# Output projection in fp32r passes, its first group inside the attention, and MLP weight splits two steps ahead

## The chip, the cores and the metric

The kernel runs on one core of one Trainium2 chip. The metric is the device time of one execution in microseconds, as the median of several; lower is better.

## The reference

Two layers. The first is an RWKV block (time mixing with a recurrence over 100 tokens, then channel mixing) for 16 sequences x 100 tokens x 512 channels. The second is a perceiver cross-attention with an MLP, and the change lies in it. What it computes (`x` is the context of 16 x 361 x 512, `latents` the first layer's output):

```python
q = latents @ q_w + q_b
kv = concatenate([x, latents]) @ kv_w + kv_b          # k and v, 16 heads of 32
attn = softmax(where(mask, q k^T / 32, -inf))
attn_out = (attn v).reshape(b, k_len, 512)
attn_out = attn_out @ out_w + out_b + latents          # residual
out = attn_out * rsqrt(mean(attn_out^2) + 1e-6) * postnorm_w
out = gelu(out @ mlp_w1 + mlp_b1) @ mlp_w2 + mlp_b2    # 512 -> 2048 -> 512
return out + latents
```

## The kernel before

Activations are laid out with channels on the 128 partitions (CT = 4 chunks of channels) and tokens along the free axis; the 1600 tokens are four groups of GT = 400. Each engine has its own program, written out by hand; the order of an engine's instructions is the order of its code, and semaphores (`wait_ge`, `then_inc`) are all that ties engines together. `Signal.at(g, k)` is the count that stands for the k-th event of turn g.

**Exact products.** Most matrix products run as three fp32r passes, `exact` (L757 to L761): high weights x high data, low weights x high data, high weights x low data. For that each operand is split: ScalarE copies it to fp32r (the high half) and VectorE or GpSimd subtracts this from the raw values (the low half). A plain `mm` with fp32 operands is one instruction in the code and two records in the trace.

**Attention.** 64 steps M (STEPS; 16 sequences s x 4 groups of heads m), software-pipelined: TensorE does in step M the scores of M (`scores`, L1059), the transposes of the probabilities of M-1 (`turn_probs`, L1070), the value product of M-2 (`weigh_values`, L1086) and a part of the latent keys and values of later sequences (`latents`). VectorE adds the mask and takes the minimum (`least`), copies transposes and scales the output (`scale_out`); ScalarE does the exponentials (`exponent`), its transposes (`keep_probs`) and the latent splits (`split_lat`, after steps 12 and 28); GpSimd places latent keys (`place_keys`) and does the low halves of the latents. The steps 64 and 65 empty the pipeline. SyncE issues the DMAs in one queue order (L698 to L726): loads for s + 2, the output of s - 1 to `o_mid`, and at s = 15 the attention output and residual of token group 0 and three MLP weight chunks. The output weights `w_o` (1 MB, fp32) are loaded at the attention's start.

**Between attention and MLP** (from L1131 on TensorE, L1556 on ScalarE, L1983 on VectorE): TensorE multiplies the value bias with `w_o` (L1189, 16 one-column products), VectorE adds this to the output bias; `project_out(0)` (L1145) multiplies `w_o` with the attention output in plain fp32, VectorE adds bias and residual (`residual`, L1951); ScalarE squares (L1517), `mean_square` (L1152) sums over channels with a matrix of 1/512 in four fp32 products, ScalarE takes the root (L1521), VectorE inverts and scales (L1955, L1958), ScalarE and VectorE make the halves of `mid` (L1533, L1962).

**MLP.** `mlp(g, ...)` runs once for each of the four groups. In step f (0 to 17) TensorE makes hidden tile f from `mid` (12 passes) and adds tile e = f - 2 to the four output banks (12 passes). A hidden tile goes from PSUM through GELU on ScalarE (L1544), the high half on GpSimd (L1653) and the low half on VectorE (L1971) back to TensorE, in a ring of four buffers. The next group's `project_out` stands behind step 3 and its `mean_square` behind step 7. The eight MLP weight chunks (w_1 and w_2 in four parts each) are split by `high_w` on ScalarE and `low_w` on VectorE: three before the MLP (EARLY_W), the others in pairs at steps 4, 8 and 12 of the first group. SyncE's `group_io` loads the next group's inputs behind the store of the last group's output.

## Time and profile before

| | us |
|---|---|
| median of 3 runs | 1777.49 |
| lowest, highest | 1775.96, 1783.83 |
| profiled execution, its own time | 1779.4 |
| its span, first to last instruction | 1777.6 |
| TensorE busy | 1578.1 (89%) |
| VectorE busy | 1040.6 (59%) |
| ScalarE busy | 706.9 (40%) |
| GpSimd busy | 507.3 (29%) |

The mean granted TensorE clock is 0.928 of full speed. The attention's 64 steps lie between about 1078 and 1406 us, the MLP between 1443 and 1771. Engines are PE (TensorE), PEld (its weight loads), DVE (VectorE), ACT (ScalarE), POOL (GpSimd) and SP (SyncE). Busy time is counted for each engine by itself, and matmul records overlap in part; the steady distance from one pass to the next is shorter than one record.

### The profile page before, as it was taken

How to read it: one execution, taken by the hardware profiler on the slowest of the kernel's cores; microseconds unless marked ns; L12 is line 12 of the kernel's file. 1: busy time of each engine (PE TensorE's matmuls, PEld its weight loads, DVE VectorE, ACT ScalarE, POOL GpSimd, SP SyncE). 2: the span in 40 equal slices, each digit the busy share in tenths (PEclk: the TensorE clock that was granted, in tenths of full speed). 3: DMA queues.
4: the chain of work that ended last, by engine and by line, in shares of the span. 5: the costliest groups of instructions: out<-in, count | busy, mean ns of one | idle time of the engine just before them, and what ended most of it. 6: DMA issues, size and time to landing. Idle time of an engine off the chain costs nothing.

```text
span 1777.6 us, 25989 instructions
## 1 busy us (share of the span) xinstructions
PE 1578.1 (89%) x10096; PEld 1263.9 (71%) x10096; DVE 1040.6 (59%) x1788; ACT 706.9 (40%) x1486; POOL 507.3 (29%) x243
## 2 busy tenths in 40 slices
PE   4799999589888989889898879999999879999998
PEld 2678788467566656567777776676766658898998
DVE  3625545389878989656556536887788534222221
ACT  3343442323222333324424336878777523121211
POOL 0504314298767878600000011101000001111111
PEclk7697898889999999889998889999999889999999
DMA  4021210899998988611211215445334520202010
GB/s 165 19 93 38 74 64 28 255 269 277 282 279 265 272 266 268 199 60 54 93 56 38 82 52 170 123 120 119 101 104 108 215 79 1 74 1 74 0 37 19
DMA packets 133472, 217.53 MB, mean 122 GB/s; under 512 B 27120, under 2 KB 97392, under 8 KB 133360
## 3 DMA queue, kind: packets, MB, share of 16 engines
q1 hardware_dynamic: 113408, 162.88, 29.0%
q10 hardware_dynamic: 19952, 53.11, 10.5%
q8 instruction: 75, 1.23, 0.3%
q14 instruction: 37, 0.30, 0.1%
HBM read 159.08 MB, written 56.89 MB: 121 GB/s over the span
## 4 chain that ended last, share of the span: by engine, by line
PE 67%; DMA 12%; DVE 8%; issue 6%; ACT 4%; POOL 2%; SPq 0%; ACTq 0%; DVEq 0%; POOLq 0%
PE ps_all L759 17%; PE ps_all L761 15%; PE ps_all L760 15%; DMA ctx_raw<-ctxT 6%; PE ps_all L1070 3%; PE ps_all L1059 3%; DMA k_mid<-k_out 3%; PE ps_all L1145 3%; PE ps_all L1086 2%; DVE masked_s L1903 2%; PE ps_all L846 1%; PE ps_all L790 1%; DMA lat_raw<-x_mid 1%; DMA res_in<-x_mid 1%; POOL mixed_raw L1574 1%
## 5 line engine op out<-in xcount | busy, mean ns | idle before, releaser
L1617 POOL TENSOR_TENSOR ring<-ring,rec_in 128x1600 f32<-128x1600 f32 x64 | 232.1, 3628 | 73.0 <-DVE ring L1754 73.0
L1754 DVE TENSOR_TENSOR_SCAN ring<-rec_in,ps_all 128x400 f32<-128x400 f32 x256 | 238.7, 974 | 8.5
L1475 ACT ACTIVATE probs<-masked_s,row_min 100x472 f32<-100x472 f32 x256 | 174.3, 682 | 59.8 <-DVE row_min L1903 58.6
L1903 DVE CUSTOM_DVE_ANT_0 masked_s<-ps_all,mask_r 100x472 f32<-100x472 f32 x256 | 155.4, 645 | 61.4 <-PE ps_all L1059 61.4
L1744 DVE TENSOR_TENSOR ps_all<-ps_all,values 128x792 f32<-128x792 f32 x128 | 124.6, 973 | 70.6 <-ACT ps_all L1293 65.9
L1653 POOL TENSOR_TENSOR hid_hi<-hid,one 128x400 fp32r<-128x400 f32 x64 | 54.7, 854 | 354.1 <-ACT hid L1544 354.1
L1971 DVE TENSOR_TENSOR hid_lo<-hid,hid_hi 128x400 fp32r<-128x400 f32 x64 | 36.8, 575 | 200.2 <-POOL hid_hi L1653 200.2
L1544 ACT ACTIVATE hid<-ps_all,vec 128x400 f32<-128x400 f32 x64 | 38.1, 596 | 258.0 <-PE ps_all L761 258.0
L1574 POOL TENSOR_TENSOR mixed_raw<-mixed_raw,ext 128x1600 f32<-128x1600 f32 x16 | 67.7, 4264 | 205.9 <-DVE mixed_raw L1704 205.9
L1070 PE MATMUL ps_all<-heads_sb,probs 100*124 100x100 f32 x1024 | 111.8, 252 | 8.2 <-ACT pT L1481 5.8
L759 PE MATMUL ps_all<-ctx_hi,w_ck_hi 128*128 128x364 f32 x256 | 92.3, 360 | 29.7 <-ACT k_out L1324 22.5
L1070 PEld LDWEIGHTS ps_all<-heads_sb,probs 100*124 100x124 f32 x1024 | 96.9, 139 | 22.6 <-issue 12.4
L759 PE MATMUL ps_all<-mid_hi,w_hi 128*128 128x400 f32 x256 | 90.4, 353 | 12.0 <-DVE mid_lo L1962 9.3
L1624 POOL TENSOR_TENSOR kk_raw<-kk_raw 128x400 f32<-128x400 f32 x16 | 14.2, 898 | 278.4 <-ACT kk_raw L1402 278.4
L759 PE MATMUL ps_all<-w_cv_hi,ctx_hi 128*124 128x512 f32 (+1 forms) x192 | 85.0, 443 | 9.1 <-ACT v_out L1332 9.1
L759 PEld LDWEIGHTS ps_all<-ctx_hi,w_ck_hi 128*128 128x128 f32 x256 | 51.5, 201 | 52.6 <-ACT k_out L1324 32.3
L760 PE MATMUL ps_all<-mid_hi,w_lo 128*128 128x400 f32 x256 | 88.9, 347 | 0.0
L761 PE MATMUL ps_all<-mid_lo,w_hi 128*128 128x400 f32 x256 | 88.6, 346 | 0.0
L760 PE MATMUL ps_all<-ctx_hi,w_ck_lo 128*128 128x364 f32 x256 | 88.2, 345 | 0.0
L761 PE MATMUL ps_all<-ctx_lo,w_ck_hi 128*128 128x364 f32 x256 | 88.1, 344 | 0.0
L760 PE MATMUL ps_all<-hid_hi,w_lo 128*128 128x400 f32 x256 | 88.0, 344 | 0.0
L761 PE MATMUL ps_all<-hid_lo,w_hi 128*128 128x400 f32 x256 | 87.9, 343 | 0.0
(279 smaller groups left out, 3992.2 us busy)
## 6 DMA issues: line engine op xcount, KB each, us to landing
values<-rec_mid ACTq DMA_DIRECT2D x126, 400.0 KB, 7.0
rec_mid<-rec_out SPq DMA_DIRECT2D x16, 800.0 KB, 3.6
rec_in<-rec_mid SPq DMA_DIRECT2D x16, 800.0 KB, 7.9
v_mid<-v_out SPq DMA_DIRECT2D x48, 248.0 KB
val_sb<-v_mid SPq DMA_DIRECT2D x16, 744.0 KB
k_mid<-k_out SPq DMA_DIRECT2D x64, 182.0 KB, 8.0
key_sb<-k_mid SPq DMA_DIRECT2D x16, 728.0 KB, 5.6
ctx_raw<-ctxT SPq DMA_DIRECT2D x16, 722.0 KB, 16.3
```

The costliest lines, as they stand in the source:

```text
L759: mm(ps, weights[0], moving[0], start=first, stop=False)
L760: mm(ps, weights[1], moving[0], start=False, stop=False)
L761: return mm(ps, weights[0], moving[1], start=False, stop=last)
L1059: last = mm(bank[a][0:LEN, 0:KEYS], q_sb[s % 2][rows_a, m, :], key_sb[s % 2][rows_a, m, :], start=True, stop=True)
L1070: done = nc.tensor.transpose(bank[4 + a % 2][0:KT_W, k * LEN:(k + 1) * LEN], src[0:LEN, k * KT_W:(k + 1) * KT_W], ident[0:LEN, 0:LEN])
L1475: af(probs[M % 2 * 4 + a][0:LEN, 0:KEYS], masked_s[a][0:LEN, :], ACT.Exp, bias=row_min[0:LEN, M % 2, a:a + 1], scale=-1.0, accum_out=row_s ...
L1574: tt(m, m, ext[:, :, :, 1:LEN + 1], ALU.add).then_inc(mixed_ready.sem, 1)
L1617: tt(ring[U % RING], ring[U % RING], spread(rec_in[T % CT][:, 2, :], 1, 4), ALU.mult).then_inc(weighed.sem, 1)
L1653: tt(hid_hi[f % 4], hid[f % 4], one.broadcast_to([P, GT]), ALU.mult).then_inc(hid_hi_set.sem, 1)
L1744: v.tensor_tensor(product, spread(by_seq(bank[5][:, 0:GT])[:, :, 0:LEN - 1], 1, 2), values[n].rearrange("p j (b l) -> p j b l", b=GB)[:, : ...
L1754: last = v.tensor_tensor_scan(ring[U % RING][:, i, :], w, bank[i][:, 0:GT], 0.0, ALU.mult, ALU.add)
L1903: v.tensor_tensor_reduce(masked_s[a][0:LEN, :], bank[a][0:LEN, 0:KEYS], mask_r[s % 2][0:LEN, :], 1.0, MASKED, ALU.add, ALU.min, accum_out= ...
```

## The change

- The output projection runs as `exact` passes. ScalarE splits `w_o` after attention step 22, GpSimd subtracts at sequence 7; `w_o` is loaded before the attention, in the channel-mixing stage, to another place.
- The value bias is added when the attention output is split (`high_attn`, `low_attn`), so the bias product and `out_bias` are gone.
- Group 0's inputs are loaded at s = 11, split after step 56, and its projection runs in the steps 64 and 65 (`first_group`). For this group GpSimd makes the low halves.
- The residual is loaded into `mid` itself. The squares of the four chunks are added on VectorE (`fold`) and the mean takes one product.
- The MLP weight chunks from number 3 on are split one at a time, two steps before they are due.
- For the groups 1 to 3: input load at the start of the group before, splits at steps 4 and 5, projection behind step 6, squares at 7, `fold` at 8, mean behind 9, root and scaling at 10. The ring of hidden tiles has three buffers (HID).

The diff, cut to its core; the bodies of `high_w`, `high_mid`, `low_w` and `low_mid` are unchanged and only moved:

```diff
+HID = 3
...
@@ SyncE, channel-mixing stage, behind load_x3(1)
+            for n in (1, 2):
+                sp.wait_ge(cv_stored[n].sem, 16 * SEQS)
+            sp.wait_ge(ctx_full.sem, CHUNKS * SEQS)
+            sp.dma_start(w_o[2], rows(w_out)).then_inc(weights_in[2].sem, 16)
@@ SyncE, attention
-            sp.dma_start(w_o, rows(w_out)).then_inc(weights_in[2].sem, 16)
...
+                if s == SEQS - 5:
+                    sp.wait_ge(k_full.sem, CT * GROUPS)
+                    for p in range(2):
+                        sp.wait_ge(o_stored[p].sem, 16 * 5)
+                    sp.dma_start(attn_s[2], group_cols(o_mid, 0)).then_inc(attn_in.sem, 16)
+                    sp.dma_start(mid, group_cols(x_mid, 0)).then_inc(attn_in.sem, 16)
                 if s == SEQS - 1:
-                    sp.wait_ge(k_full.sem, CT * GROUPS)
                     sp.wait_ge(v_full.sem, SEQS)
                     sp.wait_ge(lat_keys.sem, SEQS)
-                    for p in range(2):
-                        sp.wait_ge(o_stored[p].sem, 16 * 7)
-                    sp.dma_start(attn, group_cols(o_mid, 0)).then_inc(attn_in.sem, 16)
-                    sp.dma_start(res_in, group_cols(x_mid, 0)).then_inc(attn_in.sem, 16)
                     for n in range(EARLY_W):
                         load_mlp_w(n)
+                    sp.wait_ge(s_full.sem, STEPS - CT)
+                    load_mlp_w(3)
...
+            sp.wait_ge(s_full.sem, STEPS)
+            load_mlp_w(4)
             store_o(SEQS - 1)
...
+            for g in range(GROUPS):
+                if g + 1 < GROUPS:
+                    sp.wait_ge(cstd_ready.sem, cstd_ready.at(g))
+                    sp.wait_ge(mid_lo_set.sem, mid_lo_set.at(g))
+                    sp.dma_start(attn_s[2], group_cols(o_mid, g + 1)).then_inc(attn_in.sem, 16)
+                    sp.dma_start(mid, group_cols(x_mid, g + 1)).then_inc(attn_in.sem, 16)
+                if g == 0:
+                    for n in range(6, 2 * W_CHUNKS):
+                        load_mlp_w(n)
+                if g > 0:
+                    sp.wait_ge(c_out.sem, 16 * g)
                 sp.dma_start(res_out, group_cols(x_mid, g)).then_inc(out_in.sem, 16)
@@ TensorE
+            def out_chunk(ps, g, ct):
+                cols = slice(ct * P, (ct + 1) * P)
+                for kt in range(CT):
+                    last = exact(ps[:, 0:GT], (w_o[0][:, kt, cols], w_o[1][:, kt, cols]), (attn_s[0][:, kt, :], attn_s[1][:, kt, :]),
+                                 kt == 0, kt == CT - 1)
+                last.then_inc(oc_full.sem, 1)
+            def mean_square(ps, g):
+                pe.wait_ge(folded.sem, folded.at(g))
+                mm(ps[:, 0:GT], mean_ones, square_sum, start=True, stop=True).then_inc(ms_full.sem, 1)
+            def first_group(cts):
+                pe.wait_ge(wo_lo.sem, wo_lo.at(0))
+                pe.wait_ge(attn_lo.sem, attn_lo.at(0))
+                for ct in cts:
+                    out_chunk(bank[ct], 0, ct)
...
+                if M > STEPS:
+                    first_group((2, 3))
                 if M > 1:
                     turn_inverse(M - 2)
...
+                if M == STEPS:
+                    first_group((0, 1))
                 if 0 < M <= STEPS:
                     pe.wait_ge(p_ready.sem, p_ready.at(M - 1))
                     turn_probs(M - 1, 2)
...
             def project_out(g):
+                pe.wait_ge(attn_lo.sem, attn_lo.at(g))
+                pe.wait_ge(cstd_ready.sem, cstd_ready.at(g - 1))
                 for ct in range(CT):
+                    if ct >= 2:
+                        pe.wait_ge(resid_ready.sem, resid_ready.at(g, ct - 1))
+                    out_chunk(bank[6 + ct % 2], g, ct)
...
@@ ScalarE
+            def high_attn(g):
+                act.wait_ge(attn_in.sem, 32 * g + 32)
+                for ct in range(CT):
+                    af(attn_s[0][:, ct, :], attn_s[2][:, ct, :], ACT.Identity, bias=vcol("v_b", ct)).then_inc(attn_hi.sem, 1)
+            def first_group(M):
+                if M == 22:
+                    high_out_w()
+                if M == STEPS - 8:
+                    high_attn(0)
+                if M == STEPS:
+                    high_w(0)
...
-                    if first and f % CT == 0:
-                        for n in (f // CT * 2, f // CT * 2 + 1):
-                            if n >= EARLY_W:
-                                high_w(n)
+                    if first and f % 2 == 1 and EARLY_W <= f // 2 + 2 < 2 * W_CHUNKS:
+                        high_w(f // 2 + 2)
...
-                    act.wait_ge(hid_lo_set.sem, hid_lo_set.at(g, max(f - 3, 0)))
+                    act.wait_ge(hid_lo_set.sem, hid_lo_set.at(g, max(f - HID + 1, 0)))
...
+            norm_c(0)
+            root_c(0, True)
+            for n in range(1, EARLY_W):
                 high_w(n)
+            high_mid(0)
@@ GpSimd
+                if s == 7:
+                    pool.wait_ge(wo_hi.sem, wo_hi.at(0))
+                    tt(w_o[1], w_o[2], w_o[0].bitcast(F32), ALU.subtract).then_inc(wo_lo.sem, 1)
+                if s == SEQS - 1:
+                    pool.wait_ge(attn_hi.sem, attn_hi.at(0))
+                    i = VECS.index("v_b") * CT
+                    tt(attn_s[2], attn_s[2], spread(vec[:, i:i + CT], 2, GT), ALU.add).then_inc(attn_biased.sem, 1)
+                    pool.wait_ge(attn_biased.sem, attn_biased.at(0))
+                    for ct in range(CT):
+                        tt(attn_s[1][:, ct, :], attn_s[2][:, ct, :], attn_s[0][:, ct, :].bitcast(F32), ALU.subtract).then_inc(attn_lo.sem, 1)
...
-                    pool.wait_ge(hid_used.sem, hid_used.at(g, max(f - 3, 0)))
+                    pool.wait_ge(hid_used.sem, hid_used.at(g, max(f - HID + 1, 0)))
@@ VectorE
+            def low_attn(g):
+                for ct in range(CT):
+                    dve.wait_ge(attn_hi.sem, attn_hi.at(g, ct + 1))
+                    v.scalar_tensor_tensor(attn_s[1][:, ct, :], attn_s[2][:, ct, :], vcol("v_b", ct), attn_s[0][:, ct, :].bitcast(F32),
+                                           ALU.add, ALU.subtract).then_inc(attn_lo.sem, 1)
+            def residual(ps, g, ct):
+                dve.wait_ge(attn_in.sem, 32 * g + 32)
+                dve.wait_ge(oc_full.sem, oc_full.at(g, ct + 1))
+                v.scalar_tensor_tensor(mid[:, ct, :], ps[:, 0:GT], vcol("out_b", ct), mid[:, ct, :], ALU.add, ALU.add).then_inc(resid_ready.sem, 1)
+            def fold(g):
+                dve.wait_ge(sq_ready.sem, sq_ready.at(g))
+                v.tensor_reduce(square_sum, square_c.rearrange("p c n -> p n c"), mybir.AxisListType.X, ALU.add).then_inc(folded.sem, 1)
...
+                if M > STEPS:
+                    first_group((2, 3))
                 if M > 1:
                     scale_out(M - 2)
...
+                    if not last_group and f == 5:
+                        low_attn(g + 1)
+                    if not last_group and f == 6:
+                        for ct in range(CT):
+                            residual(bank[6 + ct % 2], g + 1, ct)
                     if not last_group and f == 8:
-                        norm_c(g + 1)
+                        fold(g + 1)
+                    if not last_group and f == 10:
+                        invert_c(g + 1)
+                        scale_c(g + 1, range(CT))
...
             low_w(0)
+            fold(0)
+            invert_c(0)
+            scale_c(0, range(CT))
+            low_w(1)
+            low_mid(0)
+            low_w(2)
```

## Rows read from the trace of the kernel before

**Rows 1.** Stretches of MLP groups 1, 2, 4: length, busy per engine, clock, DMA share, GB/s

```profile
1442.80:1531.00 88.20, 85.58 (x426) 79.13 (x427) 30.08 (x32) 24.56 (x26) 13.66 (x16) 0.98 0.00 1
1531.00:1616.30 85.30, 83.65 (x427) 77.48 (x426) 21.07 (x31) 15.55 (x21) 13.67 (x16) 1.00 0.11 39
1701.50:1771.30 69.80, 69.78 (x384) 69.44 (x382) 11.40 (x20) 9.53 (x16) 13.67 (x16) 1.00 0.07 24
```

**Rows 2.** Chain of waits, attention's end to MLP's start: start us, us, what

```profile
1405.94 6.96 PE ps_all L1189 x32
1412.90 13.71 PE ps_all L1145 x32
1426.63 0.65 DVE mid L1951
1427.30 1.54 ACT attn L1517
1428.89 4.57 PE ps_all L1152 x8
1433.48 0.60 ACT std L1521
1434.11 2.66 DVE rstd L1955
1436.80 2.28 DVE mid L1958 x4
1439.24 1.54 ACT mid_hi L1533
1440.91 1.84 DVE mid_lo L1962
```

**Rows 3.** Timeline of TensorE, last transposes and last value product

```profile
1401.49 1.59 PE L1070 MATMUL ps_all<-heads_sb,probs 100*124 100x100 f32 x8
...
1403.91 1.56 PE L1086 MATMUL ps_all<-pT,val_sb 124*32 124x100 f32 x32 [0.66 <-ACT inv_T L1485]
```

**Rows 4.** Stretches of 1 us, the number before the DMA share is the granted clock

```profile
1400.00:1401.00 1.00, 1.00 (x24) 0.88 (x27) 0.57 (x2) 0.25 (x2) 0.00 (x0) 1.00 0.00 0
1402.00:1403.00 1.00, 1.00 (x8) 0.94 (x6) 0.23 (x1) 0.50 (x1) 0.00 (x0) 0.50 0.00 0
1445.00:1446.00 1.00, 1.00 (x5) 1.00 (x4) 0.00 (x0) 0.00 (x0) 0.00 (x0) 0.60 0.00 0
```

**Rows 5.** Chain of waits at step 12 of the first MLP group

```profile
1504.47 1.91 ACT w_hi L1527
...
1506.41 2.30 DVE w_lo L1945
```

**Rows 6.** TensorE's waits in the MLP: us in total, times, longest

```profile
PE ps_all L759 <- DVE w_lo L1945: 2.6, 1, 2.6
```

**Rows 7.** Chain of waits, the four mean products of one group, full clock

```profile
1574.11 2.69 PE ps_all L1152 x8
```

**Rows 8.** Page, costliest groups: count, busy us, mean ns of one, idle before and releaser

```profile
L1653 POOL TENSOR_TENSOR hid_hi<-hid,one 128x400 fp32r<-128x400 f32 x64 | 54.7, 854 | 354.1 <-ACT hid L1544 354.1
L1971 DVE TENSOR_TENSOR hid_lo<-hid,hid_hi 128x400 fp32r<-128x400 f32 x64 | 36.8, 575 | 200.2 <-POOL hid_hi L1653 200.2
L1544 ACT ACTIVATE hid<-ps_all,vec 128x400 f32<-128x400 f32 x64 | 38.1, 596 | 258.0 <-PE ps_all L761 258.0
```

**Rows 9.** Timeline of TensorE, scores of the attention steps 25, 26, 29 and 30

```profile
1205.22 1.05 PE L1059 MATMUL ps_all<-key_sb,q_sb 32*100 32x472 f32 x8
1210.19 1.05 PE L1059 MATMUL ps_all<-key_sb,q_sb 32*100 32x472 f32 x8
...
1225.26 1.05 PE L1059 MATMUL ps_all<-key_sb,q_sb 32*100 32x472 f32 x8
1232.06 1.05 PE L1059 MATMUL ps_all<-key_sb,q_sb 32*100 32x472 f32 x8
```

**Rows 10.** Timeline of SyncE's queue, the last value stores of the context

```profile
790.03 10.25 SPq L549 DMA_DIRECT2D v_mid<-v_out  x3
```

More of the change, by code:

```diff
@@ L181, in rwkv_perceiver @@
         rstd = sb("rstd", [P, GT])
-        q_bias, out_bias = (sb(n, [P, CT]) for n in ("q_bias", "out_bias"))
+        q_bias = sb("q_bias", [P, CT])
         phase_at = mem.word
@@ L472, in rwkv_perceiver @@
         o_stored = [sig(f"o_stored{p}") for p in range(2)]
-        mlp_w_hi, mlp_w_lo = (first.later(5, 2 * W_CHUNKS) for first in (off_hi, off_lo))
+        wo_hi, wo_lo = (first.later(5, 1) for first in (off_hi, off_lo))
+        mlp_w_hi, mlp_w_lo = (first.later(6, 2 * W_CHUNKS) for first in (off_hi, off_lo))
+        attn_hi, attn_lo = (first.later(SEQS + GROUPS, CT) for first in (h_hi_set, h_lo_set))
+        oc_full, ms_full = sig("oc_full", CT), sig("ms_full")
+        folded = ff_ready.later(CT * GROUPS, 1)
+        attn_biased = qb_ready.later(1)
         attn_in = sig("attn_in")
@@ L489, in rwkv_perceiver @@
         c_out = sig("c_out")
-        ob_full, ob_set = sig("ob_full"), sig("ob_set")
-        front_c = {("o", ct): (resid_ready, ct + 1) for ct in range(CT)} | {"ms": (cstd_ready, 1)}
-        rf = Results(nc, ctx, "rf", bank[6:8], front_c)
         block = ctx.enter_context(nc.Block())
@@ L1178, in mlp @@
                             last = exact(bank[ct][:, 0:GT], (w_2[e // CT][0][:, e % CT, cols], w_2[e // CT][1][:, e % CT, cols]),
-                                         (hid_hi[e % 4], hid_lo[e % 4]), e == 0, e == FT - 1)
+                                         (hid_hi[e % HID], hid_lo[e % HID]), e == 0, e == FT - 1)
                         last.then_inc(hid_used.sem, 1)
-                    if not last_group and f == 3:
+                    if not last_group and f == 6:
                         project_out(g + 1)
-                    if not last_group and f == 7:
-                        mean_square(g + 1)
-            i = VECS.index("v_b") * CT
-            for ct in range(CT):
-                for kt in range(CT):
-                    last = mm(bank[5][:, ct:ct + 1], w_o[:, kt, ct * P:(ct + 1) * P], vec[:, i + kt:i + kt + 1], start=kt == 0, stop=kt == CT - 1)
-            last.then_inc(ob_full.sem, 1)
-            project_out(0)
-            mean_square(0)
+                    if not last_group and f == 9:
+                        mean_square(bank[6], g + 1)
             mlp(0, True, False)
@@ L1546, in mlp @@
+                    if not last_group and f == 7:
                         norm_c(g + 1)
-                    if not last_group and f == 8:
-                        root_c(g + 1)
+                    if not last_group and f == 10:
+                        root_c(g + 1, False)
                 if not last_group:
                     high_mid(g + 1)
-            for n in range(EARLY_W):
+            norm_c(0)
+            root_c(0, True)
+            for n in range(1, EARLY_W):
                 high_w(n)
-            norm_c(0)
@@ L1940, in _ @@
                         mask_keys(s + 1)
-            def low_w(n):
-                dve.wait_ge(mlp_w_hi.sem, mlp_w_hi.at(0, n + 1))
-                v.tensor_tensor(mlp_w[n][1], mlp_w[n][2], mlp_w[n][0].bitcast(F32), ALU.subtract).then_inc(mlp_w_lo.sem, 1)
-            def residual(g):
-                dve.wait_ge(attn_in.sem, 32 * g + 32)
-                for ct in range(CT):
-                    ps = rf.take(dve, g, ("o", ct))
-                    v.scalar_tensor_tensor(mid[:, ct, :], ps[:, 0:GT], out_bias[:, ct:ct + 1], res_in[:, ct, :], ALU.add, ALU.add).then_inc(resid_ready.sem, 1)
@@ L1953, in norm_c @@
[L1953 to L1962 removed]
+                if M == STEPS:
+                    first_group((0, 1))
@@ L1964, in mlp @@
             def mlp(g, first, last_group):
                 for f in range(FT):
-                    if first and f % CT == 0:
-                        for n in (f // CT * 2, f // CT * 2 + 1):
-                            if n >= EARLY_W:
-                                low_w(n)
+                    if first and f % 2 == 1 and EARLY_W <= f // 2 + 2 < 2 * W_CHUNKS:
+                        low_w(f // 2 + 2)
                     dve.wait_ge(hid_hi_set.sem, hid_hi_set.at(g, f + 1))
-                    v.tensor_tensor(hid_lo[f % 4], hid[f % 4], hid_hi[f % 4].bitcast(F32), ALU.subtract).then_inc(hid_lo_set.sem, 1)
@@ L1972, in mlp @@
-                    if not last_group and f == 3:
-                        residual(g + 1)
+                    v.tensor_tensor(hid_lo[f % HID], hid[f % HID], hid_hi[f % HID].bitcast(F32), ALU.subtract).then_inc(hid_lo_set.sem, 1)
+                    if not last_group and f == 5:
+                        low_attn(g + 1)
+                    if not last_group and f == 6:
+                        for ct in range(CT):
+                            residual(bank[6 + ct % 2], g + 1, ct)
                     if not last_group and f == 8:
-                        norm_c(g + 1)
+                        fold(g + 1)
@@ L1976, in mlp @@
+                    if not last_group and f == 10:
+                        invert_c(g + 1)
+                        scale_c(g + 1, range(CT))
                 if not last_group:
```

138 lines of the change are left out of this document (67 added, 71 removed).

## The prediction

> **What bounds the kernel now.** I read the span by stretches of the last stage first. [rows 1] has the four groups of the MLP: the last one, which prepares nothing for a successor, keeps TensorE busy for 69.78 of its 69.80 us, so a group is 16 steps of 24 multiplications, 384 in all, at 0.182 us each. The reader is to see the other two numbers against it: 88.2 us for the first group and 85.3 us for the second (the third is like the second). The surplus of 18.4 and 15.5 us is the preparation of the next group, and it lies on TensorE's path. Then the chain of waits between attention and MLP [rows 2]: from 1405.94 to 1442.79, 36.85 us, it goes through ten pieces, of which two (the bias product, 6.96 us, and the output projection, 13.71 us) are matrix work and the others a serial hand-over between VectorE, ScalarE and TensorE. Third, TensorE's timeline of the last attention steps [rows 3], and the granted clock there [rows 4]: it is full up to 1401, and half right after, while little is left to multiply. Last, the one pause of TensorE inside the first group, with a weight split that starts only when it is due [rows 5, 6].
>
> **MLP groups.** The projection becomes 4 x 4 x 3 = 48 passes of the same kind as the MLP's, 48 x 0.182 = 8.74 us. The mean square becomes one fp32 multiplication in place of four: a quarter of 2.69 us, 0.67 us [rows 7]. A group then is 69.8 + 8.74 + 0.67 = 79.2 us. The second and third group lose 85.3 - 79.2 = 6.1 us each, 12.2 together (in these the late arrival of the group's input goes too, since its load is no longer queued behind the store of the output: what is late next is nothing, it now has four steps of 4.36 us).
> The first group loses more, since the weight splits are now spread at one in two steps: the pause [rows 6] goes. It keeps its slow start: half clock from 1442.8 to about 1445.7 [rows 4], 1.45 us. 88.2 - 79.2 - 1.45 = 7.5 us. MLP sum: 19.7 us.
> Two covers could fail. The ring of hidden tiles shrinks from four to three. A tile's chain is 0.596 + 0.854 + 0.575 = 2.03 us [rows 8], and it is wanted one and a half steps, 6.5 us, after its product; GpSimd's buffer was released before the product even began. I cost it at nothing. The other is the next group's split: behind the fifth GELU ScalarE takes four copies (2.4 us, at 0.596) and, in the first group alone, a weight split of 1.91; VectorE then 2.30 for the weights [rows 5], 0.58 for the tile and four subtractions (2.4). From the fifth product that is 0.6 + 2.4 + 1.9 + 2.3 + 0.6 + 2.4 = 10.2 us, and the projection wants it after 2.5 steps, 10.9 us. It fits by 0.7; if GpSimd's copy delays two of these by 0.85 each it is a pause of 1 us, once. In the steady groups nothing of this is close: low halves are ready 4 us early. VectorE is held in the projection until its residual adds are done, and the low tile queued behind them is wanted two steps later. ScalarE's Sqrt with two table loads, VectorE's reciprocal and four scalings were there before, two steps earlier; they still end before the step that needs the tiles behind them.
>
> **The hand-over.** I rebuilt it from row to row, from TensorE's position at 1401.49 [rows 3]. The 24 passes of chunks 0 and 1 go in there. The clock has just fallen [rows 4]; at the MLP's start it took 2.9 us of dense work to come back, so I take about 3.2 us at half rate (9 or 10 passes) and the rest at 0.182: 5.9 us (bounds 4.4 and 8.0). Then the transposes at full clock (half of 1.59, 0.8), chunks 2 and 3 (4.4), the inverse and its copy (the 0.83 between the two rows), the last value product (half of 1.56): 1414.2. VectorE: the last scaling (0.4, as from the product's end to 1405.94), the first weight split 2.3 (it stands ahead of the fold in its queue), and the fold, 1600 elements: the trace has no such reduction, so I take 1.84, the row of the same size [rows 2], between 0.9 and 3.7 (half of it and twice). To 1418.8. Mean square 0.7 to 1.1, Sqrt 0.60, reciprocal 2.66, scaling 2.28: 1425.3. The high half (1.54) runs on ScalarE beside the second weight split on VectorE (2.3), which is longer, and then the low half 1.84: 1429.4, and 0.3 for hand-overs from engine to engine, 1429.7. Against 1442.8 that is 13.1 us. What is late next is this serial chain itself, no longer a product.
> The Trainium skill, page "VectorE: DVE Perf Modes", section "Rules for kernel authors", says to expect the lowest rate for a reduction and to restructure where it is on the hot path; it is on it here, and no run shows it so far. By that rule the fold would be as in my sum, only not better.
>
> **Paid in the attention.** ScalarE gets the split of the output weights at step 22 and four biased copies of group 0 at step 56. The nearest row is a split of 1600 elements (1.5 us) that it does at step 28: the scores of step 30 start 6.80 us after those of 29, where the like steps are 4.97 apart [rows 9], so 1.83 us lost, part of it a wait for the low half. Two insertions: I take 1.5 each, 3.0 together, between 0 (ScalarE waits for VectorE in each step) and 5. GpSimd's share (2048 elements, then 1600 for the bias and 4 x 400) is 4.4 + 3.4 + 3.4 us by its 0.854 per 400 [rows 8]; step 56 starts eight steps of under 5 us ahead of 1401, so this ends some 20 us before its first use.
> The rule against this, from "SBUF — State Buffer" in the Trainium skill, "Who interferes with whom": a VectorE instruction with two SBUF inputs and a GpSimd one that reads SBUF block each other. The attention's VectorE work reads one side from PSUM, so by the rule too nothing is added there.
> SyncE: the 1 MB load of the output weights moves ahead to a place behind the last value stores, around 800 us [rows 10], with waits for work already done there; the queue then has nothing due for 40 us, so nothing. The loads of group 0 go up to step 44 (1.6 MB), and the first MLP weights no longer wait for the seventh store pair: both hidden, 0 to 1 us of delay for a key load.
>
> **Sum.** 13.1 - 3.0 = 10.1 at the hand-over, 19.7 in the MLP: 29.8 us. The profiled execution took 1779.4 us (span 1777.6 and 1.8 around it), which gives 1749.6; it stands 1.9 above the median of 1777.5, so the median should be 1747.7, say 1748.
>
> **Rivals.**
> A, half clock through the whole tail: all 48 early passes at 0.333 instead of 0.182 cost 7.3, of which 1.5 are in the sum, and after an idle stretch of some 10 us the MLP starts cold for longer, 1.5 to 3. For it: the clock is down at 1402 and stayed low until well after. Against it: the work there is now dense. Gain 30 - 8 = 22, 1756.
> B, cheaper than costed: the insertions fit in ScalarE's waits (3.0), the clock does not fall (1.5), the fold is short. 1743.
> C, the attention pays: ScalarE, GpSimd and the 1.6 MB at step 44 each lengthen several steps, 12 us in place of 3. For it only the 1.83 of [rows 9]. 1757 to 1760.
> D, slower: the ring of three decides every step. It has one place, GpSimd's wait for the tile used three steps back, and 64 steps; to eat 30 us it must hold TensorE 0.47 us in each, and at 0.65 the result is 42 - 30 = 12 us slower, 1790. It decides only once chain and release together exceed 6.5 us, against 2.03 [rows 8].
> That the change does not do what it says would be TensorE as idle as before while the early projection waits for its split; the margin of some 20 us speaks against it, and it would end near C.
>
> **Chances.** Forecast 64, A 17, B 11, C 5, D 3 in 100. The range 1742 to 1758 takes in B and A and leaves C's end and D out. About 0.5% (9 us) is what a measurement tells from no change, so faster means below 1768.6: 0.94; within 0.5%: 0.03; slower 0.03.
>
> **What would show it.** Right: MLP groups of about 81, 79, 79 and 70 us; no TensorE wait for a weight split; the first MLP product some 28 us after the last transposes that stand at 1401.49 before, not 41; two attention steps 1 to 2 us longer. Wrong: a group above 81 us with waits for hid_lo or attn_lo, clock 0.5 for more than 4 us after 1402, or a step in the attention that grew everywhere.

## The result, and the profile after

| kernel | median us (lowest to highest) | ratio to before, 95% interval |
|---|---|---|
| before | 1780.66 (1775.96 to 1785.36) | |
| changed | 1760.2 (1757.39 to 1762.01) | 0.9886 [0.9859, 0.9914] |

The change makes the kernel 1.1% faster, some 20 us. The forecast was 1748 with a range of 1742 to 1758: sign right, size wrong. Two later comparisons give 0.9913 and 0.9906. Some 3 us of the miss are the baseline (the first three runs gave 1777.5, with a fourth it is 1780.7); the rest is a gain of 29.8 that came out as 16 to 20, by the medians of the three comparisons.

The stretches of the profiled runs, cut at the first scores, the last scores, the first MLP product and the group boundaries:

| us | before | changed | difference | forecast |
|---|---|---|---|---|
| up to the first scores | 1078.6 | 1084.4 | +5.8 | 0 |
| attention, first to last scores | 315.3 | 319.8 | +4.5 | +3.0 |
| last scores to first MLP product | 48.9 | 37.1 | -11.9 | -13.1 |
| MLP groups | 88.1, 85.3, 85.3, 69.9 | 81.9, 79.5, 79.5, 70.0 | -17.6 | -19.7 |
| span | 1777.6 | 1758.4 | -19.2 | -29.8 |

The rows above are one trace of each kernel. The first two move from trace to trace of the same code, as the experiments show.

The page of the changed kernel, span and engines:

```profile
span 1758.4 us, 26024 instructions
PE 1556.6 (89%) x10104; PEld 1266.4 (72%) x10104; DVE 1061.8 (60%) x1803; ACT 716.8 (41%) x1503; POOL 522.9 (30%) x249
```

The MLP's four groups in stretches (the columns of [rows 1]), and TensorE's waits in them (those of [rows 6]):

```profile
1441.20:1527.00 85.80, 85.74 (x457) 84.74 (x458) 41.34 (x42) 28.44 (x32) 19.04 (x17) 0.98 0.16 57
1527.00:1606.00 79.00, 79.00 (x433) 78.68 (x432) 25.98 (x35) 17.63 (x25) 13.36 (x16) 1.00 0.12 40
...
1685.00:1752.00 67.00, 67.00 (x368) 66.70 (x366) 9.21 (x16) 8.93 (x15) 13.58 (x16) 1.00 0.08 25
```
```profile
PE ps_all L785 <- DVE mid_lo L2014: 9.6, 1, 9.6
```

The dots stand for the third group, which is like the second. TensorE is full in every group, and its one wait is the one for the first `mid`. Neither a weight split nor a hidden tile holds it: the ring of three costs nothing.

The chain of waits from the last scores on; it answers to [rows 2]. L785 to L787 are the fp32r passes, L1986 the low half of a weight chunk, L2001 `fold`, L1152 the mean product:

```profile
1404.16 1.09 PE ps_all L1085 x8
...
1411.47 1.49 PE ps_all L1112 x32
1412.96 0.63 PE ps_all L785
...
1417.61 0.19 PE ps_all L786
1417.98 0.69 PE ps_all L1096 x8
...
1423.60 0.93 PE ps_all L1112 x32
1424.55 0.26 DVE o_T L1982
1424.81 2.20 DVE w_lo L1986
1427.01 2.78 DVE attn_raw L2001
1429.92 1.69 PE ps_all L1152 x2
1431.63 0.60 ACT std L1531
1432.26 2.66 DVE rstd L2005
1434.95 2.27 DVE mid L2010 x4
1437.22 2.20 DVE w_lo L1986
1439.42 1.75 DVE mid_lo L2014
1441.21 0.70 PE ps_all L785
```

The bias product and the plain projection are gone. The 48 early passes lie between 1412.9 and 1423.2, and behind them everything is serial, VectorE above all. Two weight splits (2.20 each) stand on this chain.

The granted clock over the early passes (stretches, as in [rows 4]):

```profile
1411.40:1414.00 2.60, 2.60 (x37) 2.30 (x37) 1.17 (x5) 0.96 (x1) 0.00 (x0) 0.53 0.00 0
1414.00:1423.00 9.00, 9.00 (x55) 8.83 (x53) 1.90 (x3) 0.90 (x2) 0.00 (x0) 1.00 0.01 2
1429.00:1441.00 12.00, 1.67 (x2) 0.50 (x2) 9.48 (x8) 5.73 (x4) 0.00 (x0) 0.50 0.22 82
```

It is half (1.2 GHz) until 1414 and full (2.4 GHz) for nearly all early passes, so rival A is out. In the serial stretch it falls to half again, and the mean product and the first MLP passes pay for that.

Last, the timeline at attention step 23, where the `w_o` split went in. Columns: start, duration, engine, line, operation, output and inputs, in brackets the idle time before it and who ended that:

```profile
1202.00 1.90 ACT L1547 ACTIVATE w_o_hi__235<-w_o_raw__236 128x2048 fp32r<-128x2048 f32 x1
1203.97 4.58 POOL L1701 TENSOR_TENSOR w_o_lo__234<-w_o_raw__236,w_o_hi__235 128x2048 fp32r<-128x2048 f32 x1 [0.92 <-ACT w_o_hi__235 L1547]
1204.42 0.88 PE L1096 MATMUL ps_all<-heads_sb,probs 100*124 100x100 f32 x8 [1.82 <-ACT pT L1517]
1206.88 0.54 PE L786 MATMUL ps_all<-lat_hi,w_kk_lo 128*128 128x400 f32 x1
1207.21 0.54 PE L787 MATMUL ps_all<-lat_lo,w_kk_hi 128*128 128x400 f32 x1
1207.48 1.16 DVE L1958 COPY inv_b<-row_inv 100x128 f32<-100x128 f32 x1
...
1214.46 0.23 DVE L1958 COPY inv_b<-row_inv 100x128 f32<-100x128 f32 x1
```

Three things follow from one insertion. TensorE stands 1.82 us for the transposes that ScalarE delayed. The passes after it then come 0.33 us apart instead of 0.18: here the pause was followed by half clock. And VectorE's little copy, 0.23 us in other steps, takes 1.16 and ends at 1208.64, where GpSimd's subtraction ends (1208.55). This step takes 8.26 us against 4.91 for its like before. The Trainium skill ("SBUF — State Buffer", "Who interferes with whom") names copies among the VectorE operations that can take the ports it shares with GpSimd, whereupon one of the two engines blocks; the trace agrees, with 1.16 against 0.23.

Which of the three costs time can be read from other traces of the same code. The same step in the kernel of the run `e3_wo_at_attention`:

```profile
1204.23 0.88 PE L1093 MATMUL ps_all<-heads_sb,probs 100*124 100x100 f32 x8 [1.81 <-ACT pT L1514]
1206.14 0.34 PE L783 MATMUL ps_all<-lat_hi,w_kk_lo 128*128 128x400 f32 x1
1206.33 0.34 PE L784 MATMUL ps_all<-lat_lo,w_kk_hi 128*128 128x400 f32 x1
1207.28 1.17 DVE L1955 COPY inv_b<-row_inv 100x128 f32<-100x128 f32 x1
```

Pause and held copy are the same, but the passes come 0.19 us apart, and the step takes 6.70 us: 1.8 over its like, which is the pause alone. So the held copy costs no time here, and half clock costs 1.6. Of nine traces with the splits in one piece, the clock fell in this step in four (8.3 us) and stayed full in five (6.7), after the same pause of 1.81 us. Behind the second insertion, step 57, the pause is 1.63 us; there it fell in three (8.3 to 8.4) and stayed full in six (6.8). What decides whether it falls is not shown. The step after the first insertion is 0.5 shorter each time. The two insertions thus cost 3.1 us in a trace where the clock stays full, 4.7 where it falls once (as here) and 6.3 where it falls twice.

### The profile page after: what moved, and what is told of

Same layout as the page of the kernel before. It is cut to its first block, busy times and chain, and to the rows that moved or that the text cites. A ratio compares the mean times of both kernels' runs of the same rounds, so it can differ in the third digit from the quotient of the medians.

```text
span 1758.4 us, 26024 instructions
## 1 busy us (share of the span) xinstructions
PE 1556.6 (89%) x10104; PEld 1266.4 (72%) x10104; DVE 1061.8 (60%) x1803; ACT 716.8 (41%) x1503; POOL 522.9 (30%) x249
## 3 DMA queue, kind: packets, MB, share of 16 engines
q1 hardware_dynamic: 113408, 162.88, 30.1%
## 4 chain that ended last, share of the span: by engine, by line
PE 63%; DMA 10%; issue 10%; DVE 8%; ACT 4%; POOL 3%; SPq 2%; ACTq 0%; DVEq 0%; POOLq 0%
PE ps_all L785 17%; PE ps_all L786 16%; PE ps_all L787 16%; DMA k_mid<-k_out 6%; PE ps_all L1096 3%; DMA ctx_raw<-ctxT 3%; PE ps_all L1085 3%; PE ps_all L1112 2%; DVE masked_s L1968 2%; SPq L547 1%; POOL mixed_raw L1629 1%; DMA lat_raw<-x_mid 1%; ACT probs L1511 1%; PE ps_all L872 1%; DVE pT L1973 1%
## 5 line engine op out<-in xcount | busy, mean ns | idle before, releaser
L1718 POOL TENSOR_TENSOR hid_r<-hid,one 128x400 fp32r<-128x400 f32 x64 | 59.1, 925 | 304.3 <-ACT hid L1598 304.3
L2054 DVE TENSOR_TENSOR hid_r<-hid,hid_r 128x400 fp32r<-128x400 f32 x64 | 37.8, 593 | 171.1 <-POOL hid_r L1718 171.1
L785 PE MATMUL ps_all<-ctx_hi,w_ck_hi 128*128 128x364 f32 x256 | 94.9, 371 | 31.3 <-ACT k_out L1360 24.5
L1096 PEld LDWEIGHTS ps_all<-heads_sb,probs 100*124 100x124 f32 x1024 | 97.1, 140 | 25.4 <-issue 14.6
L785 PE MATMUL ps_all<-mid_hi,w_hi 128*128 128x400 f32 x256 | 90.2, 353 | 9.6 <-DVE mid_lo L2014 9.6
L785 PEld LDWEIGHTS ps_all<-ctx_hi,w_ck_hi 128*128 128x128 f32 x256 | 53.3, 208 | 54.3 <-ACT k_out L1360 35.1
L785 PE MATMUL ps_all<-w_cv_hi,ctx_hi 128*124 128x512 f32 (+1 forms) x192 | 84.3, 439 | 8.5 <-ACT v_out L1368 8.5
L787 PE MATMUL ps_all<-ctx_lo,w_ck_hi 128*128 128x364 f32 x256 | 89.8, 351 | 0.0
L787 PE MATMUL ps_all<-mid_lo,w_hi 128*128 128x400 f32 x256 | 88.6, 346 | 0.0
L786 PE MATMUL ps_all<-hid_r,w_lo 128*128 128x400 f32 x256 | 88.4, 345 | 0.0
L787 PE MATMUL ps_all<-hid_r,w_hi 128*128 128x400 f32 x256 | 88.0, 344 | 0.0
```

The lines of the kernel that those rows point to most:

```text
L785: mm(ps, weights[0], moving[0], start=first, stop=False)
L786: mm(ps, weights[1], moving[0], start=False, stop=False)
L787: return mm(ps, weights[0], moving[1], start=False, stop=last)
L1096: done = nc.tensor.transpose(bank[4 + a % 2][0:KT_W, k * LEN:(k + 1) * LEN], src[0:LEN, k * KT_W:(k + 1) * KT_W], ident[0:LEN, 0:LEN])
L1718: tt(hid_hi[f % HID], hid[f % HID], one.broadcast_to([P, GT]), ALU.mult).then_inc(hid_hi_set.sem, 1)
```

## The experiments

Each ratio is to the kernel before, run on the same chip. "From the start" is the span from the first scores to the end, which leaves out what lies ahead of the attention: 699.0 us before, 674.0 in the changed kernel.

**Both kernels again.** No edit.

> The kernel before once more, for its trace. In the two traces so far the changed kernel starts its first attention step 5.8 us later than the kernel before (1084.4 against 1078.6), and the distance grows in the stage of the recurrence and the context products (from 0.4 us at 413 to 5 us at 680), whose code is the same in both. Theory 'scatter': this stage, fed by DMA, ends some us earlier or later from execution to execution; then this trace can start its attention anywhere between about 1076 and 1086. Theory 'layout or early load': the change itself (tiles shifted by 32 bytes, the output weights' load in the channel-mixing stage) costs it; then this trace starts it at 1078.6 within 1 us.

> The changed kernel once more, timed. Scatter: the start of the first attention step moves by some us against 1084.4, while the stretch from there to the end (674.0 us) stays within 1 us; ratio 0.985 to 0.990. Layout or early load: the start stays at 1084.4 within 1 us.

Before: span 1784.4, from the start 699.3. Changed: 1762.46 us, 0.9913 [0.9884, 0.9941], from the start 674.3. So in these two pairs of traces the time from the attention on repeats within 0.3 us (-25.0 both times), while the time ahead of it does not: the kernel before starts its scores at 1078.6 in one trace and 1085.1 in the other. The 5.8 us of the first table can thus be scatter. A third trace of the changed kernel, `e9_after`, has 680.5 from the start instead of 674: its steps 13, 29 and 57 are 6.1 us longer together. The medians differ by 16 to 20 us, these stretches by 25, 25 and 19: something is lost ahead of the attention or in some executions within it, and a few traces can't say how much.

**The load of `w_o` back at the attention's start.**

```diff
-            sp.dma_start(w_o[2], rows(w_out))   # behind load_x3(1)
+            sp.dma_start(w_o[2], rows(w_out))   # behind the first load_values
```

> The changed kernel with the load of the output weights put back to the attention's start. If the early load costs what happens between 800 and 849 us (the distance of the two traces grew by 1.5 us there), that stretch is 1.5 us shorter and the time 1 to 1.5 us lower, less what the load costs in the first attention steps (0 to 1 us). If the load is hidden in both places, the time is that of the changed kernel within 1 us, and the stretch between the two stores keeps its length.

1760.51 us, 0.9895 [0.9863, 0.9926]; first scores at 1084.9, from the start 673.7. No cost of the early load shows, within the 2 to 3 us that these few runs can tell.

**The splits inside the attention in quarters**, each in a step of its own, at 21, 22, 25, 26 and 56 to 59; GpSimd's shares likewise:

```diff
-                if M == 22:
-                    high_out_w()
-                if M == STEPS - 8:
-                    high_attn(0)
+                if M in (21, 22, 25, 26):
+                    high_out_w((21, 22, 25, 26).index(M))
+                if STEPS - 8 <= M < STEPS - 4:
+                    high_attn(0, (M - STEPS + 8,))
```

> The changed kernel with ScalarE's split of the output weights in four pieces (steps 21, 22, 25, 26), its split of group 0 in four pieces (steps 56 to 59), and GpSimd's low halves in pieces as well. My theory: the 1.9 us in one piece let TensorE pause for 1.8 us, the clock fell to half for the rest of the step, and a VectorE copy with its input in SBUF was held to the end of GpSimd's 4.6 us instruction; the two insertions cost 3.4 and 1.8 us. In pieces of 0.5 us they fit in ScalarE's waits of 0.65 and 0.35 us per step: scores 0 to 63 take 316 us instead of 319.8, 3 to 4.5 us gained. Rival: ScalarE's work is paid wherever it stands; then the 64 steps still take 318.5 to 320.

1765.26 us, 0.9933 [0.9907, 0.996]: no gain in the time. The trace shows why that is not the whole answer. The steps with an insertion, and the shorter one behind the first, now lose some 1.4 us together, against 4.7 before. But the attention took 322.4 us, 2.3 more than in the trace beside it, and not the 316 expected, since two old steps behind `split_lat` (13 and 29) took 9.7 and 8.7 us here. Over all traces they take from 5.9 to 9.8 and from 5.9 to 11.2. ScalarE's row for `split_lat` ahead of step 13, in the changed kernel's first trace and in its third (`e9_after`):

```profile
1150.53 1.54 ACT L1408 ACTIVATE lat_hi<-lat_raw 128x1600 fp32r<-128x1600 f32 x1 [0.53 <-DMA lat_raw<-x_mid]
1153.41 1.54 ACT L1408 ACTIVATE lat_hi<-lat_raw 128x1600 fp32r<-128x1600 f32 x1 [2.23 <-DMA lat_raw<-x_mid]
```

ScalarE waits for the load of the latents, 0 to 2.2 us by trace. TensorE then stands 0.7 to 3.1 us, and in some traces half clock follows here too. These are the 6.55 and 9.77 us of step 13 in the two traces. Why the load lands late in some executions is open.

**VectorE's order at the hand-over**: `fold` first, both weight splits out of the chain's way.

```diff
-            low_w(0)
             fold(0)
+            low_w(0)
             invert_c(0)
             scale_c(0, range(CT))
-            low_w(1)
             low_mid(0)
+            low_w(1)
             low_w(2)
```

> The changed kernel with VectorE's queue at the hand-over in another order: the fold before the first weight split, the low half of mid before the second one. By the chain of waits the fold then starts when the squares are ready (1425.4 instead of 1426.9) and the low half when the high half is (0.6 us earlier): the first MLP product starts 2.1 us earlier, counted from the scores of step 63 (37.05 us now). Rival: the weights' low halves become the last thing TensorE waits for, and the start moves by less than 0.5 us.

The hand-over is 35.07 us, 2.0 shorter. The median of 1760.11 is within the noise of the changed kernel's. The two splits on the chain were 4.4; the gain is 2.0, since without them the chain goes through the squares (1.55) and the high half of `mid` (1.54) on ScalarE, which the splits had covered for the most part.

**First group's projection behind the attention's last step.**

```diff
@@ TensorE and VectorE, M = STEPS and STEPS + 1
-                    first_group((0, 1))
-                    first_group((2, 3))
@@ behind o_done
+            first_group(range(CT))
```

> The changed kernel with group 0's projection behind the attention's last step instead of inside steps 64 and 65; splits and loads stay where they are. My theory: the 48 passes are in series with the last transposes and the last value product in both places, and being inside only hides the copies between them (about 2 us) and keeps the clock up; so 2 to 5 us longer from the scores of step 63 to the first MLP product. Rival, the forecast's view, that the projection left the path with its 13.7 us: then 9 us or more longer.

1762.3 us, 0.9904 [0.9868, 0.994]; the hand-over 38.36 us, 1.3 longer. Its chain:

```profile
1413.05 0.27 DVE o_T L1979
1413.37 0.45 PE ps_all L785
...
1422.23 0.20 PE ps_all L787
1422.52 0.63 DVE mid L1994
```

The attention itself now ends at 1413, and the 48 passes run in one piece at full clock, 9.1 us; the early ones took 10.0 with the last transposes between them. To have them inside the attention buys 1.3 of the 11.9 us, less than the 2 to 5 expected. The other 10.6 are the bias product that is gone (6.96) and a cheaper projection (9.1 against 13.71), less some 1 us that the rest of the chain lost.

**Weight splits in pairs again**, at the steps 4, 8 and 12.

```diff
-                    if first and f % 2 == 1 and EARLY_W <= f // 2 + 2 < 2 * W_CHUNKS:
-                        high_w(f // 2 + 2)
+                    if first and f % CT == 0:
+                        for n in (f // CT * 2, f // CT * 2 + 1):
+                            if n >= EARLY_W:
+                                high_w(n)
```

> The changed kernel with the MLP weight splits from number 3 on in pairs again, when they are due (steps 4, 8 and 12). The pause of 2.8 us at step 12 comes back, and one at step 8 that the mean products covered before, 2 to 2.5 us: first MLP group 4 to 6 us longer than its 81.9. Rival: the group's other work has moved enough for the splits to be hidden in pairs too: under 1 us.

1773.84 us, 0.9965 [0.9943, 0.9987]. The first group takes 94.6 us instead of 81.9. TensorE's waits in the first two groups, two stretches, and the chain just before:

```profile
PE ps_all L785 <- DVE w_lo L1988: 8.2, 2, 4.2
```
```profile
1480.00:1500.00 20.00, 15.95 (x73) 15.55 (x72) 9.16 (x6) 6.81 (x6) 2.01 (x3) 0.83 0.00 0
1500.00:1520.00 20.00, 15.81 (x77) 15.14 (x76) 11.54 (x11) 8.54 (x8) 3.11 (x4) 0.91 0.00 1
```
```profile
1483.80 1.54 ACT square_c L1526
1485.34 1.80 ACT w_hi L1537
1487.16 2.30 DVE w_lo L1988
```

With the new order of the MLP a pair of splits queues behind the next group's squares. Two pauses of 4.1 and the half clock behind them (8.2 us of pause, and 4 to 5 of slow passes) make up 12.7 us, where 4 to 6 were expected. Without the one-at-a-time splits group 1 would be 6.5 us slower than before, not 6.2 faster: they are worth 12.7 us there, not the 2.6 of the old pause in [rows 6].

**Projection in plain fp32**, the low halves left out of the product (16 products with the high halves alone).

```diff
-                    last = exact(ps[:, 0:GT], (w_o[0]..., w_o[1]...), (attn_s[0]..., attn_s[1]...), ...)
+                    last = mm(ps[:, 0:GT], w_o[0]....bitcast(F32), attn_s[0]....bitcast(F32), ...)
```

> The changed kernel with the projection in plain fp32 again (16 products of the high halves; the low halves are left out of the product). 16 x 0.672 = 10.75 us against 48 x 0.183 = 8.8: the second and third MLP group 2.0 us longer each, the first 2.0, the hand-over 2 to 4. In all 8 to 10 us. Rival: the passes' gain is taken back by what their splits cost elsewhere, which stays here; then this shows under 5 us.

1769.12 us, 0.9937 [0.9915, 0.996]. Groups of 84.3, 81.5, 81.5 us, hand-over 39.1: 2.0 us more for each projection (2.4 in the first group). The chain shows both halves of the early one:

```profile
1417.13 5.88 PE ps_all L1145 x16
...
1423.69 5.40 PE ps_all L1145 x16
```

5.40 us for 8 products at full clock is 0.675 each, against 0.549 for three passes. 16 x 0.126 = 2.0: the difference the groups show.

**Where the tiles lie.** `out_bias` took 8 words (32 bytes of each partition) ahead of nearly all tiles. The change removes it, so nearly every later tile moves down by 32 bytes, from a multiple of 64 to halfway between two (a few small tiles go the other way, and those that the change lays at fixed places, `w_o` and what follows it there, stay on multiples). Five kernels test that; the edit is one line in each:

```diff
 # changed kernel, and best version: 8 unused words where out_bias lay
         q_bias = sb("q_bias", [P, CT])
+        mem.word += 8
 # before, out_bias put at the end of the memory
-        q_bias, out_bias = (sb(n, [P, CT]) for n in ("q_bias", "out_bias"))
+        q_bias = sb("q_bias", [P, CT])
+        mem.at(MEM_WORDS - 8)
+        out_bias = sb("out_bias", [P, CT])
+        mem.at(phase_at)
 # before, with 8 or 16 unused words behind both
+        mem.word += 8     # or 16
```

> The changed kernel, timed in five rounds beside the next three. In two traces each, what lies behind the start of the attention is 25.0 us shorter than in the kernel before (674.0 and 674.3 against 699.0 and 699.3), but the medians differ by 16 to 20 us only. So 5 to 9 us are lost ahead of the attention, on average, in code that is the same. Ratio 0.988 to 0.991 again, if that is steady.

> The changed kernel with 8 unused words where the output bias lay, so that every tile behind it has its old address again. Theory 'layout': the shift by 32 bytes of all tiles slows the stages ahead of the attention (their DMA-fed part above all); then this is 5 to 9 us faster than the changed kernel as it is, near 1754. Rival 'scatter': the early stages end some us earlier or later from run to run whatever the layout (the kernel before itself had 1078.6 and 1085.1 us); then it is within 3 us of the changed kernel.

> The kernel before with the output bias moved to the end of the memory, so that all its tiles lie 32 bytes lower, as in the changed kernel; nothing else differs. Layout: 5 to 9 us slower than the kernel before. Scatter: within 3 us of it.

> The kernel before with 8 unused words (32 bytes a partition) put behind the two bias tiles, ahead of every later tile, and nothing else changed. In the kernel before the later tiles begin at multiples of 64 bytes. Theory S (what counts is that they stand 32 bytes off such a multiple): as slow as the kernel before with its tiles 32 bytes lower, 1.003 of the kernel before, some 5 us, nearly all of it ahead of the attention. Theory T (the tiles' place relative to some fixed place, so that lower costs and higher need not): 1.000, or below it. Theory N (no effect of the address, the earlier 0.3% came by chance): 1.000 within 0.1%.

> The same with 16 unused words (64 bytes a partition): the later tiles are moved, and begin at multiples of 64 bytes again. Theory S: 1.000 of the kernel before, within 0.1%, while the one with 8 words is at 1.003. Theory T (any move of the tiles changes the time): as far from 1.000 as the one with 8 words. Theory N: 1.000 for both.

| kernel | later tiles | ratio to before, 95% interval |
|---|---|---|
| changed | halfway | 0.9906 [0.9885, 0.9927] |
| changed, 8 words | multiple of 64 | 0.9878 [0.9856, 0.9901] |
| before, 32 bytes lower | halfway | 1.0031 [1.0012, 1.005] |
| before, 32 bytes higher | halfway | 1.0029 [1.0009, 1.0049] |
| before, 64 bytes higher | multiple of 64 | 1.0003 [0.9984, 1.0021] |

That the place of the tiles costs 0.3%, some 5 us, is shown: the kernel before is slower by that with its tiles 32 bytes lower and with them 32 higher, and the changed kernel is 5.7 us faster with them back up by 32. So it is not the direction of the shift. That the place halfway between multiples of 64 is what costs is likely and not proven: 64 higher gives no difference to the kernel before, but its interval overlaps that of 32 higher (medians 1782.9 and 1784.1).

What carries the loss is not shown. DMA queue q1, at the same number of packets, is busy for 30.1% in the changed kernel and 29.6% in the one with the 8 words. In the kernel before the share does not follow the place: 29.0 and 29.2% as it is, 29.4 and 29.5% lower and higher by 32, but 29.4% higher by 64 too. Where the 5 us fall is not settled either; the traces with tiles on the multiple (five, three of them of the kernel before) and without (twelve) differ in three places. The first scores start at 1081.8 against 1084.6 on the mean, with a scatter of 3 to the side in single traces. The steps 13 and 29, which wait for the latents' load, take 12.7 us together against 14.6. And a steady MLP group takes 79.3 us in both kernels with the 8 words and 79.5 in the others with this MLP, some 0.7 over all four; TensorE waits for nothing there, so transfers alone are not the whole of it.

**All that helped, together**: the 8 words, quarters, VectorE's order, and `fold` as two additions.

```diff
-                v.tensor_reduce(square_sum, square_c.rearrange("p c n -> p n c"), ..., ALU.add)
+                v.tensor_tensor(square_c[:, 0:2, :], square_c[:, 0:2, :], square_c[:, 2:4, :], ALU.add)
+                v.tensor_tensor(square_sum, square_c[:, 0, :], square_c[:, 1, :], ALU.add)
```

> The changed kernel with the 8 words back, the splits in the attention in four pieces (the inserted steps then cost 1.3 us together instead of 5.2 in the traces so far), the new order at the hand-over (2.0 us), and the fold as two additions of contiguous tiles (800 and 400 elements, 1.0 + 0.6 us by the durations of such instructions, against 2.85 for the reduction: 1.2 us). From the first scores to the end 674.0 - 3.9 - 2.0 - 1.2 = 667 us, apart from the steps 13 and 29, which move by 3 us each from run to run. If the layout costs nothing, the time is 1753 to 1758; if it does, 1747 to 1752.

> The best version so far (splits in quarters inside the attention, the low halves behind the inverse, the fold as two additions) without its 8 unused words: its tiles stand 32 bytes off a multiple of 64 again, as in the changed kernel. Theory S: 0.3% slower than with the words, 0.985 of the kernel before against 0.982, about 1752 against 1746.7 us, and the stretch from the attention's start on unchanged at some 666 us. Theory N: 0.982, 1747 us.

With the 8 words 1746.74 us (1745.24 to 1750.27), 0.982 [0.98, 0.9841]: the best version, 32 us under the kernel before and some 15 under the changed one. Without them 1753.34 us, 0.9849 [0.983, 0.9868]: the 0.3% again, though here the two intervals touch. My expectation that nothing changes from the attention's start on failed: 670.6 us against 665.9. One step behind `split_lat` (29) took 11.2 us against 5.9, more than the whole difference: ScalarE waited 2.1 us for the latents' load, TensorE stood 3.0 us, and half clock followed. Chance or address can't be told from one trace.

The best version's chain at the hand-over (33.4 us):

```profile
1417.59 1.54 ACT square_c L1527
1419.16 1.00 DVE square_c L2004
1420.19 0.57 DVE attn_raw L2006
1420.77 2.20 DVE w_lo L1989
1422.96 2.57 DVE rstd L2010
1425.56 2.28 DVE mid L2015 x4
1427.87 1.54 ACT mid_hi L1544
1429.44 1.83 DVE mid_lo L2019
```

The fold takes 1.6 us instead of 2.8, the weight split lies beside the mean and the root (2.3 us of other engines), and no step with an insertion is above 5.5 us. Of the four parts only the 8 words showed a gain in the time by themselves; the quarters and the order did not, and the new `fold` was not timed alone.

## Why the prediction was wrong, step by step

**The step that failed: "so nothing" for what lies ahead of the attention.** The sum has terms for the hand-over, the insertions and the MLP, and leaves all other code at its old time. I priced the one edit ahead of the attention, the load of `w_o`, and no cost of it shows. I did not price the removal of `out_bias` from the memory. It moves nearly every later tile by 32 bytes, which costs 0.3%, about 5 us: shown on the kernel before (1.0031 and 1.0029) and put back by 8 words (0.9906 to 0.9878). No row of the trace before could have shown it, but the diff did: that the addresses change could be read there, and I gave them neither a price nor a place in the range. How the loss divides between the time ahead of the attention and what follows, and what carries it, stays open.

**Mis-sized terms**, 4.8 us more by the first pair of traces:
- The two insertions: 3.0 predicted, 4.7 measured, 3.1 to 6.3 by trace. What was not in the sum is the half clock that follows TensorE's pause in some executions, 1.6 us each time; with the clock full the 3.0 hold. That they do is in part luck: the row they rest on, 1.83 us lost behind `split_lat` [rows 9], has in it a wait of 0.79 for the latents' load, where the prediction speaks of a wait for the low half. Where it is missing (`e1_before_again`), the step takes 5.85 us, only 0.9 over its like. "The attention's VectorE work reads one side from PSUM, so by the rule too nothing is added there" was wrong on its fact: the copy of the inverse reads and writes SBUF, and GpSimd holds it; but this cost no time. GpSimd's own times were right (4.4 and 6.8 predicted, 4.58 and 6.89 measured).
- The hand-over: 28.2 us from the reference point predicted (1401.49 to 1429.7). Measured on the same scale, by the last scores, it ends at 1430.9. The early passes were cheaper (24 of them 4.9 us, 5.9 predicted, as only the first few ran at half clock). The fold was dearer: 2.85 us against the 1.84 of an elementwise instruction on as many elements, inside my bound of 3.7. The mean product took 1.7 against 0.7 to 1.1, as the clock was half again.
- The MLP: -17.6 against -19.7. The steady groups are 79.5 against 79.2 and lose 5.8 each against 6.1. The first loses 6.2 against 7.5 and stands 2.4 above the steady ones, not 1.45: its first ten passes, at half clock, cost 1.6 of that, and the rest is not explained.

With 5 for the address, of which some 0.7 is in the MLP's 2.1 already, these make an estimate of 9 of the 29.8, which leaves 20 to 21; the medians give 16 to 20.

**What was right.** The mechanism of the main parts: full TensorE in the MLP, no wait of TensorE for a split, no cost for the ring of three (D), early passes mostly at full clock (against A), and a hand-over bound by VectorE's serial work. One reason was too small: I had the MLP's gain in group 1 from the pause that could be seen, and the pairs showed that the new order would have made a far bigger one, which the spread splits prevent.

**The range.** It reached 1758, from the costs on the list. A shift of the addresses was on no list, nor was a clock that falls in one execution and not in the next, and the baseline itself moved by 3 us.

## What to carry to other kernels

When a diff adds or removes a small tile, look at what it does to the addresses behind it, and put them back on their old step (0.3% here) before comparing anything else. An insertion into a full pipeline costs the pause that it makes, and in some executions half clock behind it: cut it into pieces shorter than the slack of a step (4.7 us became 1.4 in the traces). Look at several traces of one kernel before you price a single step: here the same step takes 6.7 or 8.3 us. And when a chain turns serial, put on its engine only what the chain needs next; other work goes where it waits for another engine.

## What the runs showed of the hardware

- With nearly all tiles 32 bytes off a multiple of 64, this kernel is 0.3% slower (1.0031 and 1.0029, either sign of the shift; 0.9878 against 0.9906 with 8 words back). 64 bytes higher, 1.0003.
- The same pause of TensorE of 1.81 us in the attention was followed by passes at 0.33 us in four of nine traces and at 0.18 to 0.19 in five; half clock made the step 1.6 us longer. Two pauses of 4.1 us in the MLP lie in stretches of 20 us with a granted clock of 0.83 and 0.91.
- The load of the latents lands up to 2.2 us late for ScalarE in some executions and not at all late in others, with the same code.
- A reduction of 1600 elements over a strided view took 2.85 us; two plain additions with the same result 0.99 and 0.57.
- Three fp32r passes of 128x400 take 0.549 us together, one plain fp32 product 0.675.
- VectorE's 0.23 us copy from SBUF to SBUF took 1.16 us beside a GpSimd subtraction of 2048 elements, and the step was no longer for it.
